# Expert weights turned to bf16 in 224 pieces of 512 KB instead of 56 pieces of 2 MB, in a kernel of two attentions and a mixture of experts

**Profile.** How to read it: one execution, slowest core, us unless ns; L and a number is a source line. 1 busy time by engine, 2 the same in 40 slices (tenths; PEclk the granted TensorE clock), 3 DMA queues, 4 the chain that set the end, 5 groups by cost and what they waited for, 6 DMA issues and landing times.

```text
span 3156.6 us, 44647 instructions; the slowest of 8 cores (3085.6 to 3156.6 us)
## 1 busy us (share of the span) xinstructions
PE 2440.0 (77%) x16176; PEld 1293.8 (41%) x16176; DVE 694.4 (22%) x1261; ACT 1003.7 (32%) x1670; POOL 577.1 (18%) x600
## 2 busy tenths in 40 slices
PE   5999951355579999078719999999999999999930
PEld 2333310111234332022307666656666656656710
DVE  5422120222353212022420111101101101111025
ACT  0355541344214665056403212212212212212300
POOL 0000000000000000000153333433343333333200
PEclk9999985677889999588959999999999999999975
DMA  9899999989926999994547612659812117153136
GB/s 190 144 119 113 147 132 120 126 138 126 120 89 92 109 130 116 123 135 123 107 108 134 233 21 48 234 171 294 271 27 35 27 21 253 28 172 89 28 100 226
DMA packets 107488, 396.02 MB, mean 125 GB/s; under 512 B 47232, under 2 KB 47488, under 8 KB 88720
## 3 DMA queue, kind: packets, MB, share of 16 engines
q0 software_dynamic: 83776, 309.02, 56.6%
q1 hardware_dynamic: 23504, 84.14, 8.4%
HBM read 749.22 MB, written 182.27 MB: 295 GB/s over the span
## 4 chain that ended last, share of the span: by engine, by line
PE 65%; DMA 13%; another core or an unknown queue 10%; issue 5%; DVE 4%; ACT 3%; SPq 0%; ACTq 0%; DVEq 0%; POOLq 0%
PE sc L753 21%; PE fb L769 10%; PE cV L769 5%; PE cS L769 5%; DMA X<-xcore 4%; DMA x1s<-X 4%; PE sc L655 4%; PE cV L677 4%; PE fb L582 3%; PE fb L579 3%; PE fb L576 3%; PE cS L677 3%; PE fb L586 2%; PE sc L661 1%
## 5 line engine op out<-in xcount | busy, mean ns | idle before, releaser
L753 PE MATMUL sc<-XT,W1C 128*128 128x256 bf16 x5888 | 666.1, 276 | 56.8 <-ACT MID L1290 48.9
L1266 ACT ACTIVATE PR<-sc 128x1024 bf16<-128x1024 f32 (+3 forms) x640 | 561.1, 894 | 381.5 <-PE sc L661 227.8
L1290 ACT ACTIVATE MID<-sc,B1V 128x256 bf16<-128x256 f32 x736 | 336.8, 474 | 1003.5 <-PE sc L753 967.3
L753 PEld LDWEIGHTS sc<-XT,W1C 128*128 128x128 bf16 x5888 | 580.1, 99 | 144.0 <-issue 66.1
L655 PE MATMUL sc<-SL,KT 64*128 64x512 bf16 (+3 forms) x1280 | 235.7, 364 | 346.5 <-ACT PR L1266 343.5
L769 PE MATMUL fb<-W2C,MID 128*128 128x512 bf16 x1472 | 437.8, 379 | 0.7 <-issue 0.7
L655 PEld LDWEIGHTS sc<-SL,KT 64*128 64x128 bf16 x1280 | 63.9, 93 | 574.5 <-issue 570.9
L769 PE MATMUL cV<-W2C,MID 128*128 128x512 bf16 x736 | 279.0, 379 | 0.3 <-issue 0.3
L769 PE MATMUL cS<-W2C,MID 128*128 128x512 bf16 x736 | 278.9, 379 | 0.2 <-issue 0.2
L473 POOL DMA_INDIRECT W2C<-web,WIX x176 | 174.0, 988 | 430.2 <-PE fb L769 409.5
L441 POOL DMA_DIRECT2D web<-cc_W x56 | 28.1, 503 | 1221.0 <-PE cS L677 739.7
(11 more groups left out here) (132 smaller groups left out, 1641.7 us busy)
## 6 DMA issues: line engine op xcount, KB each, us to landing
web<-cc_W POOLq DMA_DIRECT2D x56, 2048.0 KB, 37.9
X<-xcore SPq DMA_DIRECT2D x24, 512.0 KB, 7.1
WS<-wb SPq DMA_DIRECT2D x5, 2048.0 KB, 46.9
x1s<-X SPq DMA_DIRECT2D x16, 512.0 KB, 28.5
W1C<-cc_W POOLq DMA_DIRECT2D x16, 512.0 KB
FX<-x1s SPq DMA_DIRECT2D x16, 512.0 KB, 3.7
W2C<-cc_W POOLq DMA_DIRECT2D x16, 512.0 KB
FU<-u_rows SPq DMA_DIRECT2D x16, 512.0 KB, 4.8
```

Source lines behind the costliest of these rows:

```text
L753: i = t.matmul(out=banks[hc % 4][:, 0:256], lhsT=W1C[c][:, kc * 512 + (hc % 4) * 128:kc * 512 + (hc % 4) * 128 + 128], rhs=XT[v % 2][:, kc ...
L1266: s.activation(out=PR[u % RING][:].rearrange("p (h c) -> p h c", h=2)[:, :, j * 128:512], in_=sc[u % 2][:].rearrange("p (h c) -> p h c", h ...
L1290: s.activation(out=MID[:, hc * 256:(hc + 1) * 256], in_=banks[hc % 4][:, 0:256], func=AF.Gelu, bias=B1V[n % 2][:, hc:hc + 1]).then_inc(s_g ...
```

**Starting point.**

- time, median of 3 runs: 3210.58 us (3155.88 to 3213.56)
- profiled execution, its own time: 3158.15 us
- span of its slowest core, core 7: 3156.6 us
- spans of its eight cores: 3085.6 to 3156.6 us
- PE (TensorE matmul) busy: 2440.0 us, 77%
- ACT (ScalarE) busy: 1003.7 us, 32%
- DVE (VectorE) busy: 694.4 us, 22%
- software DMA queue q0 (issued by GpSimd): 83776 packets, 309.02 MB, 56.6% of the 16 engines' span
- hardware DMA queue q1 (SyncE): 23504 packets, 84.14 MB, 8.4%
- a piece of `web` (L441), x56: 2048.0 KB written, 37.9 us from issue to landing (median)
- X<-xcore, x24: 512.0 KB, 7.1 us (median)
- x1s<-X, x16: 512.0 KB, 28.5 us (median)
- pieces of `web` issued: from 150.4 to 1399.0 us

**Computes.**

```python
x = x + _layernorm(_L0_attn_ref(_layernorm(x), Wq, bq, ...))   # attention 0: 16 heads of 64, causal
x = x + _layernorm(_L0_ffn_ref(_layernorm(x), ...))

def _L0_ffn_ref(x, ...):
    x = x + _attention(_layernorm(x, ln1_g, ln1_b), Wq, bq, Wk, bk, Wv, bv, Wp, bp)   # attention 1
    x = x + _token_moe(_layernorm(x, ln2_g, ln2_b), gate_W, gate_b, exp_W1, exp_b1, exp_W2, exp_b2)
    return x

def _token_moe(h, ...):                       # 8 experts, the best 2 of each token
    logits = flat @ gate_W + gate_b
    top_v, top_i = jax.lax.top_k(logits, TOP_K)
    w = jax.nn.softmax(top_v, axis=-1)
    ...
    for e in range(NUM_EXPERTS):
        mid = jax.nn.gelu(flat @ exp_W1[e] + exp_b1[e], approximate=False)   # 1024 -> 4096
        y_e = mid @ exp_W2[e] + exp_b2[e]                                    # 4096 -> 1024
        out = out + w_full[:, e:e + 1] * y_e
```

**Change tried.** A piece becomes a quarter: 128 rows of 2048 f32 (1 MB read, 512 KB written) instead of 512 rows (4 MB read, 2 MB written). There are 224 instead of 56, still in the same order and still at most two in flight. PACE lets piece n go at unit 5n/2 (rounded down), so four pieces per ten units where it was one per ten. The wait ahead of the weights of an expert counts 16 pieces on each of the two semaphores instead of 4. The bytes are the same, and nothing else is changed.

```diff
-PACE = [10 * n for n in range(56)]
+PACE = [5 * n // 2 for n in range(224)]
...
                         g.wait_ge(d_cv[n % 2], 16 * (n // 2))
                     if PACE[n] > 0:
                         g.wait_ge(t_c, PACE[n])
-                    src = w1_h if n % 8 < 4 else w2_h
-                    r0 = (1 + n // 8) * 2048 + (n % 4) * 512
-                    g.dma_start(out=web_h[n * 256:(n + 1) * 256, :].rearrange("r (h x) -> (r h) x", x=2048),
-                                in_=src[r0:r0 + 512, :]).then_inc(d_cv[n % 2], 16)
-
-            convert(0, 56)
+                    src = w1_h if n % 32 < 16 else w2_h
+                    r0 = (1 + n // 32) * 2048 + (n % 16) * 128
+                    g.dma_start(out=web_h[n * 64:(n + 1) * 64, :].rearrange("r (h x) -> (r h) x", x=2048),
+                                in_=src[r0:r0 + 128, :]).then_inc(d_cv[n % 2], 16)
+
+            convert(0, 224)
...
                     for k in range(2):
-                        g.wait_ge(d_cv[k], 16 * 4 * v)
+                        g.wait_ge(d_cv[k], 16 * 16 * v)
```

**Outcome.** The kernel now needs 6.4% less time.

The kernel with 224 small pieces is faster: the time is 0.9361 of the time before (95% interval 0.9301 to 0.9421). The profiled execution has a span of 2962.1 us on its slowest core, core 3, 194.5 us less than the 3156.6 us before.

A forecast was written before the change was run, and what follows sets the result against it. Beside the attentions the DMA engines were taken to bound the kernel, TensorE waiting for residual tiles. From 3158 us, gains of 60 us after 555 us and 10 us in the second attention made 3088 us; predicted 3090 us, range 3000 to 3185 us.

The forecast's parts named there:

- Turns between packets: Beside the attentions, two queues alternate on each engine; one large packet of 4 to 5 us precedes each residual-tile packet: 35 to 40 us.
- Nothing counted up to 555 us: Up to 555 us a backlog of pieces keeps the DMA engines full, so no gain was counted there.
- one packet per engine leaves engines dry: Small pieces, two in flight, one packet per engine each: engines run dry between pieces, used for the slower outcome.
- 60 of 160 us counted from 555 us on: Seven or eight quicker tile transfers from 555 us give back some 160 us; engines are 0.89 full, so 60 us counted.
- 10 us counted for one such hole in the second attention: Around 1300 us, the second attention has one hole like those of the residual tiles; 10 us gain counted.
- The conversion ends later and the experts start late: Slower case: conversion ends 300 us later, beyond unit 640, delaying the experts: 3240 us; slower by over 2% 0.13.
- The feared loss of 1.5 us on each of 224 pieces: In the slower case, engines dry between small pieces lose 1.5 us each, so the conversion ends 300 us later.

**Why the prediction had the direction right and the size wrong.**

The prediction said faster, 3088 us from 3158 us, with a range down to 3000 us. The undisturbed runs took 2943 to 2964 us. The direction held, the gain was about three times the 70 us forecast, and the range was missed.

**The main cause.** Beside the attentions, the 512 KB stores and loads of the residual tiles share the 16 DMA engines with the conversion of the expert weights, whose packets write 32 KB each. With two pieces of 2 MB in flight a store beside a load took 79 us at 475 to 555 us. With two pieces of 512 KB in flight, each one packet per engine, it took 15 to 20 us. From 400 to 560 us SyncE's queue, with the tiles, got 18.1% of the engines instead of 8.1%, the conversion 81.0% instead of 90.9%, and TensorE was busy 138.4 us instead of 53.1 us, at a DMA share of 1.00 and 0.99. Four runs bear this out: small pieces with four or eight in flight gave nearly all of the gain back (0.9916 and 0.9923 of the time before, the tiles 51 to 54 us); the large pieces, two in flight, in packets of 4 KB kept it (0.9408, the tiles 21 us); and the old pace with small pieces kept it too (2939 and 2948 us). Most likely an engine nearly always had a large packet of the conversion to turn to before, and at times has none now.

**Where the time was gained.** The prediction's terms against the profiles (core 7 before, core 3 after; us from the start of the span):

| up to | before | after | gained in this stretch | the prediction counted |
|---|---|---|---|---|
| second load of a residual tile issued (the first is at 475.1 and 415.0 us) | 555.5 | 433.0 | 122.5 | 0 |
| last store of a residual tile issued | 915.5 | 709.0 | 84.0 | 60 |
| routing ready | 1599.9 | 1328.0 | 65.4 | 10 |
| first matmul of the experts | 1656.6 | 1472.6 | -87.9 | 0 |
| end of the span | 3156.6 | 2962.1 | 10.5 | 0 |

4.5 us of the first row were there before the first store. Core 2 of both profiles shows the same picture: 116.5, 97.4, 73.0 and -67.0 us in the first four rows.

**Turns between packets: borne out, though not in every number.** The prediction worked out from 1086 packets and 28.25 MB that a large packet takes 4 to 5 us and that a row tile packet waits for about one of them. The kernel before fits: a store and a load together are 16 packets of 4 KB per engine (1 MB / 4 KB / 16), and 79.4 us / 16 is 5.0 us, while a 2 MB piece, four packets of 32 KB per engine, went through every 19 to 20 us there, which is 4.9 us a packet. The run with the large pieces in packets of 4 KB bears it out: only the order of the rows, and with it the size of the packets, was changed there. The Trainium skill, in "DMA: Bandwidth & Descriptors", section "Queues, rings and completion order", states that an engine goes round its queues packet by packet and finishes a packet before it switches; that run agrees. The runs with four and eight small pieces in flight do not come out by it in number (see what stays open).

**Nothing counted up to 555 us, because a backlog of pieces keeps the engines full: wrong, and the largest miss.** The prediction took full engines to mean that a tile has to wait. But who is served next is one thing and how full the engines are is another. With one packet per engine and piece and only two pieces, an engine most likely has at times none of the conversion's packets left, and the tile's packets, which are short, go through at once. The wait around 417 to 555 us, 137 us of the chain in two steps before, became stores of 15 to 20 us each with work between, and the tiles were 122.5 us ahead where nothing had been counted. In its own terms the prediction had this rule in hand (one packet per engine leaves engines dry), and used it only for the case in which the kernel gets slower.

**60 of 160 us counted from 555 us on, because the engines are 0.89 full there and the work must still be done: too low, but of the right size.** The tiles gained 84 us there. The conversion hardly had to be put off for them: by 600 us the changed kernel had issued 78 pieces of 512 KB where the kernel before had issued 21 of 2 MB, which is 84 of the small ones, and by 900 us it had issued 135 against 33 (132). At 870 to 960 us, where the DMA share had been 0.24, it is now 0.99.

**10 us counted for one such hole in the second attention: too low.** The chain of before has two long waits there, 87 us from 1249 us and 51 us from 1387 us; in the changed kernel the longest is 44 us, and the routing gained 65.4 us more.

**The conversion ends later and the experts start late: half right.** This was the prediction's case for a slower kernel; its sum for the gain had no such term. The conversion did become the bound, but not by running slower. It ended at about the same time (last piece issued at 1387.7 us, 1399.0 us before) while the attentions ended much sooner. This took back 88 us: of the 271.9 us by which the routing was ready sooner only 184.0 us reached the start of the experts (1656.6 us to 1472.6 us). With the last 16 pieces put behind the first block's loads the experts started 53.7 us sooner on an undisturbed core, and TensorE then waited 56.9 us for the second block's weights, so there was no gain in the time. The feared loss of 1.5 us on each of 224 pieces did not come: they went out over 1225 us (162.7 to 1387.7 us), 5.5 us each, at a DMA share near 1.

**The clock.** TensorE's granted clock rose from 0.67 to 0.94 in the stretch from 400 to 560 us, for two thirds of which TensorE stood still before. Over the attentions (150 us to their end) its busy time stayed near 1000 us (987.7 and 1003.6 us), so the clock is not what made the time shorter.

**What stays open.** With four or eight small pieces in flight a store beside a load took 51 to 54 us, not the 79 us of the large pieces with packets of the same size. Turns of one packet each don't give both: with four in flight a piece, one large packet per engine, was issued about every 5.1 us, so some ten large packets went by for the 16 of the tiles. Why tiles of 53 us instead of 79 us gained less than 1% of the time is seen in part: the slow steps went on for longer. In the kernel before they ended when the conversion had caught up with its pace (GpSimd waits for it after 556 us), and the next three steps took 39, 7 and 36 us; with four in flight three steps of 53 us follow one another and then one of 45 us. The fifth store was issued at 607.8 us before and at 602.1 us here, the last one at 915.5 and 908.7 us. That the engines run dry of the conversion's packets with two small pieces in flight was concluded from the step between two and four in flight; no record of a single engine's queue was read.

**What to carry to other kernels.**

A background transfer that fills the DMA engines need not slow the transfers on the critical path as much as it did here: small packets, or only two pieces of one packet per engine in flight, let the tiles through in 15 to 21 us instead of 79 us, at the same DMA share. When a stretch shows a DMA share near 1, look at how it is divided between the queues: 10 points of it, moved from the conversion to the tiles, made TensorE 2.6 times as busy from 400 to 560 us, and the conversion made up for it later. Then look for what the background work bounds next; here it was the start of the experts, behind the last piece in GpSimd's order of issue, and 88 us of the gain stayed there.

**What the runs showed of the hardware that was not expected.**

- Contiguous rows of one DMA from HBM to HBM merge into packets of 32 KB written. In the order in which no neighbours touch, each 2 MB piece has 448 packets more (108864 against 83776 over 56 pieces): 512 of 4 KB, one per row, instead of 64 of 32 KB. The 224 small pieces have 2688 packets more than the 56 large ones, all under 512 B and 16 for each of the 168 DMAs that were added, so a piece of 512 KB has 16 large packets.
- The packets of 4 KB cost little: at 160 to 400 us, where the queue is full in each kernel, a MB takes 240 us x 0.889 / 23.80 = 9.0 us of all engines, against 240 us x 0.925 / 25.53 = 8.7 us before. The 56 pieces were issued over 1207 us (160.7 to 1367.5 us), the 224 small ones over 1225 us.
- The step between two and four pieces of 512 KB in flight is sharp: 2943 to 2964 us against 3125 to 3140 us, with nothing left for eight to add (3125 to 3145 us).
- Small pieces of the same packet size cost the engines no more time where the queue is full: 240 us x 0.877 / 24.20 = 8.7 us per MB at 160 to 400 us, as before. At 560 to 900 us it is 340 us x 0.872 / 33.89 = 8.7 us against 340 us x 0.692 / 28.25 = 8.3 us; why it differs there is not shown.
